# Window attention with the division on channels, and layer norms as one subtraction and one product

## The diff under test

The sums of the softmax are made by a new product of the probabilities with a 128x32 matrix of ones and zeros (`sums`), so that they stand on the same partitions as the channels. VectorE takes the reciprocal of the whole 128x392 tile and multiplies the attention's output with it where it stands, in PSUM; the projection's weights are spread over 128 rows to fit. Both transposes and both copies of ScalarE are gone. Four layer norms (1, 2, u, x) no longer take four operations of two scalars for each tile, but one subtraction of the mean over four tiles (GpSimd for 1, 2 and u, VectorE for x) and one product with the inverse deviation on VectorE. The "+1" of the first norm moves into ScalarE's split, and the low half of z moves from GpSimd to VectorE. All due times of the timetable are new, and the fillers are distributed anew (167 before, 208 after).

```diff
-    pe="""... o0 o1 o2 o3 oT onT proj z2T ...""",
-    dve="""... st1 mv1 z keA ve ...""",
-    act="""... pt0 pt1 pt2 pt3 os ot z2h z2t ...""",
-    pool="""w1lo bi0 bi1 r1 pw1 mm1 zl keB sub0 sub1 sub2 sub3 r2 pw2 x1b r3 pw3 ru pwu tu""",
+    pe="""... o0 o1 o2 o3 dn proj z2T ...""",
+    dve="""... st1 mv1 z zl keA ve ...""",
+    act="""... pt0 pt1 pt2 pt3 z2h z2t ...""",
+    pool="""w1lo bi0 bi1 r1 pw1 xc1 keB sub0 sub1 sub2 sub3 r2 xc2 pw2 x1b r3 pw3 ru xcu pwu tu""",
...
-    o0="o_kept:0 os", oT="o_ready:0 on", onT="oT_ready:0 ot", proj="x1_ready:0 x1",
+    o0="o_ready:0 on", dn="o_recip:0 rc", proj="x1_ready:0 x1",
...
-            def back(g):
-                take(pe, "oT", g)
-                now(pe, "o_kept", g)
-                for t in range(GT):
-                    last = pe.transpose(bank("oT", g)[0:TOK, 128 * t:128 * (t + 1)], os_[:, cols(t)], ident)
-                last.then_inc(S["o_back"], 1)
-
-            def oT(g):
-                take(pe, "onT", g)
-                now(pe, "o_ready", g)
-                transposes(lambda t: bank("onT", g)[0:C, cols(t)], lambda t: on[:, t, :], "oT_psum")
+            def denominators(g):
+                take(pe, "dn", g)
+                now(pe, "pT_ready", g)
+                for hp in range(HEADS // 2):
+                    last = pe.matmul(bank("dn", g)[32 * hp:32 * (hp + 1), 0:GTOK], sums[:, :, :].rearrange("p h d -> p (h d)"),
+                                     pt_full[:, :, hp, :], start=True, stop=True)
+                last.then_inc(S["den_psum"], 1)
...
+                dve.tensor_copy(sums[:, :, :], k("parity")[:, 0:2].unsqueeze(2).to_broadcast([128, 2, 2 * HD]))
...
-            def normalize(g, L, dst, tiles, signal):
-                now(dve, f"rstd_{L}", g)
-                for t in range(GT):
-                    last = dve.tensor_scalar(dst[:, t, 0:C], tiles(t), mv[L][:, g.j % 2, t, 0:1], rs[L][:, g.j % 2, t:t + 1],
-                                             ALU.subtract, ALU.mult)
-                last.then_inc(S[signal], 1)
+            def scaled(dst, L, scale):
+
+                return dve.tensor_tensor(dst[:, :, :], xc[L][:, :, :], scale.unsqueeze(2).to_broadcast([TOK, GT, C]), ALU.mult)
...
             def ln1n(g):
                 now(dve, "zlo_ready", g, -1)
-                now(dve, "mean_1", g)
-                for t in range(GT):
-                    last = dve.tensor_scalar(z[:, t, :], xg[:, g.j % XBUF, C * t:C * (t + 1)], less[:, g.j % 2, 1, t:t + 1],
-                                             rs["1"][:, g.j % 2, t:t + 1], ALU.subtract, ALU.mult)
-                last.then_inc(S["z_ready"], 1)
+                now(dve, "centred_1", g)
+                now(dve, "rstd_1", g)
+                scaled(z, "1", rs["1"][:, g.j % 2, :]).then_inc(S["z_ready"], 1)
...
             def heads_sum(g):
                 now(dve, "o_ready", g, -1)
-                now(dve, "o_back", g)
-                o = bank("oT", g)[0:TOK, :].rearrange("p (t h d) -> p t h d", t=GT, d=2 * HD)
-                dve.reciprocal(rz[:, :, :], o[:, :, :, HD]).then_inc(S["o_recip"], 1)
+                now(dve, "den_psum", g)
+                dve.reciprocal(rz[:, :], bank("dn", g)[:, 0:GTOK]).then_inc(S["o_recip"], 1)
 
             def heads_out(g):
-                now(dve, "oT_psum", g, -1)
+                now(dve, "proj_psum", g, -1)
+                now(dve, "o_psum", g)
                 now(dve, "o_recip", g)
-                o = bank("oT", g)[0:TOK, :].rearrange("p (t h d) -> p t h d", t=GT, d=2 * HD)
-                dve.tensor_tensor(on[:, :, :].rearrange("p t (h d) -> p t h d", d=HD), o[:, :, :, 0:HD],
-                                  rz[:, :, :].unsqueeze(3).to_broadcast([TOK, GT, HEADS, HD]), ALU.mult)\
-                    .then_inc(S["o_ready"], 1)
+                dve.tensor_tensor(ot[:, :], bank("o0", g)[:, 0:GTOK], rz[:, :], ALU.mult).then_inc(S["o_ready"], 1)
...
             def z2n(g):
                 now(dve, "z2lo_ready", g, -1)
-                normalize(g, "2", z2, lambda t: x1[:, t, :], "z2_ready")
+                now(dve, "centred_2", g)
+                now(dve, "rstd_2", g)
+                scaled(z2, "2", rs["2"][:, g.j % 2, :]).then_inc(S["z2_ready"], 1)
...
             def gpn(g):
                 now(dve, "xlo_ready", g, -1)
                 now(dve, "x_scale", g)
-                for t in range(GT):
-                    last = dve.tensor_scalar(xn[:, t, :], tu[:, g.j, C * t:C * (t + 1)], mv["x"][:, g.j % 2, t, 0:1],
-                                             v3[:, g.j % 2, 4, t:t + 1], ALU.subtract, ALU.mult)
-                last.then_inc(S["xn_ready"], 1)
+                now(dve, "centred_x", g)
+                scaled(xn, "x", v3[:, g.j % 2, 4, :]).then_inc(S["xn_ready"], 1)
+
+            def centre_x(g):
+                now(dve, "xn_ready", g, -1)
+                now(dve, "meanvar_x", g)
+                dve.tensor_tensor(xc["x"][:, :, :], tu[:, g.j, :].rearrange("p (t c) -> p t c", c=C),
+                                  mv["x"][:, g.j % 2, :, 0].unsqueeze(2).to_broadcast([TOK, GT, C]), ALU.subtract)\
+                    .then_inc(S["centred_x"], 1)
...
-            def mean_less(g):
...
-            def split_low(g):
-
-                now(pool, "zhi_ready", g)
-                pool.tensor_tensor(zhl[:, :, 1, :], z[:, :, :], zhl[:, :, 0, :], ALU.subtract).then_inc(S["zlo_ready"], 1)
+            def centre_1(g):
+
+                now(pool, "z_ready", g, -1)
+                now(pool, "meanvar_1", g)
+                pool.tensor_tensor(xc["1"][:, :, :], xg[:, g.j % XBUF, :].rearrange("p (t c) -> p t c", c=C),
+                                   mv["1"][:, g.j % 2, :, 0].unsqueeze(2).to_broadcast([TOK, GT, C]), ALU.subtract)\
+                    .then_inc(S["centred_1"], 1)
...
-            def keep_o(g):
...
-                copy(os_[:, :], bank("o0", g)[:, 0:GTOK], "o_kept")
-
-            def oT(g):
...
-                copy(ot[0:C, :], bank("onT", g)[0:C, 0:GTOK], "oT_ready")
...
-        wp=under(v[p0 + "proj_w"].T, line(v[p0 + "proj_b"])),
+        wp=spread(v[p0 + "proj_w"].T, v[p0 + "proj_b"]),
```

More of the change, by code:

```diff
@@ L476 @@
[L476 to L481 removed]
+    csum: 1916
@@ new lines @@
+    hot: 2006
+    eoff: 2788
+    zT: 3243 3527 4242 4743 8490 9540 10629 11896 13359 15260 16277 17725 19437 20456 22146 26362 30109 33140
+        34884 36312 39221 42578 44698 47587 49306 50971 54852 56570 60344 62155 64881 69272
+    k: 3392 3748 4553 5074 8796 9719 10858 12046 13924 15488 16473 17883 19596 20654 22645 28284 31550 33571
+        35872 38972 40673 44458 45843 48692 50767 53825 55258 58126 60951 64229 68283 69874
+    q: 3422 3878 4583 6217 8766 9689 10828 12272 13895 15518 17093 18000 19786 21116 27216 29206 31521 33499
+        36912 38942 41980 44428 45813 47869 50797 53855 55228 58156 61217 62694 67596 70272
@@ new lines @@
+    v: 3452 3908 4613 5458 8682 10543 10965 12524 15033 15404 16503 18897 19855 21482 28063 30576 31847 34808
+        38125 39240 43579 44790 46512 49776 52727 54132 56699 59967 61731 66797 69637 70144
+    s0: 3657 4270 5338 6330 9011 9968 11262 13195 14466 15849 17334 19355 20751 26279 28696 31063 31968 34911
+        37613 39930 43734 45499 47195 49899 52645 54656 57894 60210 62471 66434 69456 70711
+    s1: 3787 4462 5749 6825 9206 10050 11814 13277 14548 16588 17416 19695 20860 26722 29367 31236 33167 36082
+        38330 40582 44014 45881 47472 50458 53083 55452 58429 60676 63166 67295 69538 71333
@@ new lines @@
+    pT0: 5023 6060 7530 8601 10180 11463 13682 14826 16082 17641 19252 21017 24583 27892 30496 32268 34256 37477
+        40298 43144 45085 47421 49701 51707 54738 57253 60042 62028 64899 68821 70910 72777
+    pT1: 5104 6122 7615 8643 10221 11570 13847 14917 16124 17743 19492 21146 24691 27933 30538 32549 35216 38086
+        40495 44097 46299 47605 49852 51782 54780 57295 60084 62571 65419 68914 71128 72995
+    o0: 5162 6255 7668 8938 10517 12123 13820 15155 16822 18039 19465 22077 26536 28371 31448 33628 35962 39081
+        41718 44945 46720 48239 51068 52897 56150 58070 60371 63330 65800 69913 71562 73248
@@ new lines @@
+    o1: 5232 6421 8160 9102 10656 12243 14213 15239 16946 18065 20012 22210 26563 28398 31697 33655 36720 39108
+        42131 44971 46746 48266 51095 52994 56176 58097 60398 63902 66881 69939 71659 73275
+    pT2: 5252 6169 7739 8869 10260 12075 13971 14956 16296 17913 19549 21558 25548 27972 30652 32588 35321 38282
+        40534 44224 46440 47788 49982 51940 55047 57419 60123 62609 65613 68987 71233 73050
+    pT3: 5291 6282 7778 9158 10365 12195 14010 14995 16334 17952 19816 21596 25587 28778 30790 32693 35824 38412
+        41670 44380 46588 47969 50164 52119 55585 57458 60162 63249 65719 69026 71415 73126
@@ new lines @@
+    o2: 5429 6511 8222 9297 10746 12464 14233 15557 17024 18208 20155 22488 26583 28418 31787 33675 36810 39128
+        42151 44992 46766 48286 51115 53014 56196 58341 60418 63922 66902 69960 71739 73365
```

(181 more changed lines are left out.)

663 lines of the change are left out of this document (260 added, 403 removed).

## The program it belongs to

```python
# x: (32, 56, 56, 64); 8 heads of 8 channels, windows of 7 x 7, shift 3
y = ln(x, ln1_w, ln1_b)
win = windows(roll(y, (-3, -3)))                      # (B * 64, 49, 64)
q, k, v = split_heads(win @ qkv_w.T + qkv_b)
attn = softmax(q @ k.T * 8 ** -0.5 + bias + mask)
out = (attn @ v) @ proj_w.T + proj_b
x = x + roll(from_windows(out), (3, 3))
h = gelu(ln(x, ln2_w, ln2_b) @ fc1_w.T + fc1_b)
x = x + (ln(h, ln3_w, ln3_b) @ fc2_w.T + fc2_b)
t = x.reshape(32, 3136, 64)
u = ln(t)
q, k, v = split_heads(u @ W_qkv.T + b_qkv)             # 16 heads of 4 channels
kv = einsum("bhnd,bhne->bhde", ln_std(k), ln_std(v)) / 3136
t = t + gelu((q @ kv + u) @ W_proj.T + b_proj) + u
xn = ln(ln(t))                                         # the experts: the best 2 of 8
t = t + sum_of_best_2(weight * (gelu(xn_e @ W1 + b1) @ W2 + b2))
```

## Baseline

| | |
| --- | --- |
| time, median of 3 runs | 1042.37 us (1036.81 to 1043.93) |
| span of the profiled execution, slowest core | 1036.7 us (eight cores: 1028.4 to 1036.7) |
| TensorE busy | 920.9 us, 89% |
| VectorE busy | 825.5 us, 80% |
| ScalarE busy | 752.6 us, 73% |
| GpSimd busy | 645.6 us, 62% |
| ScalarE copies os and ot | 15.8 and 15.5 us |
| GpSimd: low half of z; the two small steps ahead of z | 22.6; 6.6 and 6.7 us |
| GpSimd, an operation over 98x256 elements | 708 to 747 ns |
| TensorE waits for the low half of z2, of u (VectorE) | 7.7, 6.9 us |

### Its profile

The page is one execution under the profiler, slowest core; times in us unless marked ns, Lnnn a source line. Parts: engine busy times, 40 slices in busy tenths (PEclk is TensorE's granted clock), DMA queues, the critical chain, the costliest instruction groups (busy, mean ns, idle before and its releaser), DMA issues. The chain is left out here.

```text
span 1036.7 us, 30330 instructions; the slowest of 8 cores (1028.4 to 1036.7 us)
## 1 busy us (share of the span) xinstructions
PE 920.9 (89%) x10011; PEld 607.6 (59%) x10011; DVE 825.5 (80%) x3344; ACT 752.6 (73%) x1526; POOL 645.6 (62%) x1102
## 2 busy tenths in 40 slices
PE   5757887988789999899889999898999999999998
PEld 2536776767646666565555666666556665554444
DVE  5457798899989888987887888998888987677551
ACT  1325585767788878798777888777887888967764
POOL 2696756567676567665755767675665665467432
PEclk9768998889899999999899999999999999999999
DMA  8100000000012101111011111110120012113221
GB/s 178 19 1 9 10 6 5 6 10 6 5 38 73 41 11 37 41 42 41 9 38 37 46 38 45 42 32 16 42 71 20 24 33 68 40 38 107 70 74 41
DMA packets 30854, 39.12 MB, mean 38 GB/s; under 512 B 7336, under 2 KB 30082, under 8 KB 30436
## 3 DMA queue, kind: packets, MB, share of 16 engines
q1 hardware_dynamic: 30700, 37.19, 13.5%
HBM read 33.49 MB, written 3.69 MB: 36 GB/s over the span
## 5 line engine op out<-in xcount | busy, mean ns | idle before, releaser
L1817 ACT ACTIVATE ht<-ps,packed 128x392 f32<-128x392 f32 x512 | 268.2, 591 | 38.6 <-PE ps L1099 28.1
L1109 PE MATMUL ps<-ht,we 128*64 128x392 f32 x1024 | 195.8, 506 | 2.6 <-ACT ht L1817 0.8
L1099 PE MATMUL ps<-xs,we_hi 128*128 128x392 f16 x512 | 170.1, 332 | 3.7 <-DVE tt L1337 1.3
L1099 PE MATMUL ps<-xs,we_lo 128*128 128x392 f16 x512 | 169.1, 330 | 0.0
L1565 POOL TENSOR_TENSOR sc<-sc,mx 113x392 f32<-113x392 f32 x128 | 109.1, 869 | 49.9 <-DVE mx L1285 49.4
L1464 DVE SCALAR_TENSOR_TENSOR yg<-ps,packed,gb 128x392 f32<-128x392 f32 x128 | 77.4, 618 | 42.9 <-PE ps L1109 29.8
L1109 PEld LDWEIGHTS ps<-ht,we 128*64 128x64 f32 x1024 | 64.1, 136 | 77.4 <-issue 61.2
L1537 POOL TENSOR_TENSOR rs<-ve,cs 98x4 f32<-98x4 f32 x96 | 99.4, 1035 | 14.0 <-DVE z L1256 1.1
L1654 ACT ACT_TABLE_LOAD x72 | 92.4, 1283 | 11.0 <-DMA packed<-in_wts 8.3
L1099 PEld LDWEIGHTS ps<-xs,we_hi 128*128 128x128 f16 x512 | 51.0, 100 | 55.6 <-ACT ht L1817 13.5
L952 PE MATMUL ps<-cs,pr 113*98 113x113 f32 x512 | 71.5, 285 | 11.0 <-DVE sc L1280 4.4
(11 more groups left out here) (205 smaller groups left out, 2262.9 us busy)
## 6 DMA issues: line engine op xcount, KB each, us to landing
gb<-gates SPq DMA_DIRECT2D x128, 196.0 KB, 3.7
out_y<-yo SPq DMA_DIRECT2D x32, 98.0 KB
xg<-in_x SPq DMA_DIRECT2D x29, 98.0 KB
bias<-in_rel SPq DMA_DIRECT2D x1, 1200.5 KB, 12.8
bias<-in_w SPq DMA_DIRECT2D x2, 512.0 KB
packed<-in_wts SPq DMA_DIRECT2D x1, 871.5 KB, 7.0
gb<-in_amask SPq DMA_DIRECT2D x2, 300.1 KB
we<-in_w SPq DMA_DIRECT2D x1, 512.0 KB
```

The source lines that it names most:

```text
L1099: last = pe.matmul(bank(f"in{b}", g)[:, 0:GTOK], we1[half][:, 128 * b:128 * (b + 1)], xs[:, g.j % 2, :], start=(half == 0), stop=(half == 1))
L1109: last = pe.matmul(bank(f"out{p}", g)[C * e:C * (e + 1), 0:GTOK], we2[:, b, :], ht[:, b % 8, :], start=(h == 0), stop=(h == 1), skip_group ...
L1817: act.activation(ht[:, b % 8, :], bank(f"in{b}", g)[:, 0:GTOK], ACT.Gelu, bias=be1[:, b:b + 1], scale=1.0 / WSCALE).then_inc(S["h_ready"], 1)
```

## Forecast, written ahead of the run

The prediction took TensorE to bound the kernel. From 1042 us it subtracted 16 us of TensorE's work and 10 and 7 us of its waits, giving 1009 us; allowing for part of the reciprocal's cost, it forecast 1013 us, between 988 and 1038.

## Measured

Run time went up by 0.59%.

The kernel after takes 1048.88 us against 1042.37 us (17 runs each); the ratio is 1.0059, with a 95% interval of 1.0040 to 1.0078. It is slower by 0.6%.

The account below looks back on a forecast made before the run.

Parts of the forecast that it names:

- the fillers: On TensorE: from 167 to 208 at 0.15 us each, 6 us more.
- the sum behind the forecast: Whole kernel: 1042 less 16 us of TensorE's work and 10 and 7 us of its waits, 1009 us.
- the way to the other side: On VectorE: a reciprocal costed per element takes about 2.2 us, 60 us more in all; kernel at 1046 us.
- The premise that another engine's time counts only where TensorE already waits for it: Steady stretch: TensorE binds, busy 282.3 of 300 us; other engines' savings count only where TensorE waits for them.
- TensorE's own work: On TensorE: 38 us of transposes lost, 16 us for the sums and 6 us of fillers gained, net 16 us less.
- the transposes: On TensorE: those back (20.6 us) and those of the divided output (17.6 us) go, 38.2 us less.
- The product for the sums: On TensorE: four products of 392 columns a group, at most 0.77 us, 24 us in 32 groups; estimated 16 us.
- The waits: TensorE's waits: 10 us for the divided output and 7 us for low halves of z2 and u go.
- the divided output: TensorE's waits for the divided output, 10.0 us, go.
- the low halves of z2 and u: TensorE's 15 us of waits for these halves fall by half, counted as 7 us.
- The norms: On VectorE: four products of about 0.38 us become one of about 0.5 us, four times a group, against added steps.
- The new order: Changed timetable: if it waits for the larger reciprocal each time, the kernel would take 1046 us.

Follow-up runs that it names:

- the norms alone: The kernel before with only the norm part of the change (low half of z on VectorE too), old attention and old order: 1023.71 us, ratio 0.9833.
- the reciprocal beside the attention: The kernel after with a copy for the reciprocal, and an unread reciprocal of constant weights behind the product with the attention's output: 1059.05 us, ratio 1.0156.

## Looking back

### Why the prediction was wrong

**The main cause.** The division on channels takes the reciprocal of a tile of 392 elements a partition where 32 were enough. It takes 2597 ns instead of 346 ns, 32 times, 72 us more on VectorE (83.1 against 11.1 us). VectorE's total hides it (825.5 us before, 819.9 us after): the norms alone save 40 us of busy time, and the same steps of VectorE are busy 36 us less in the new order than they were with the old timetable (819.9 against 856.1 us). With a copy (555 ns) in its place the kernel takes 982.01 us, 5.5% under the kernel before, where the whole change takes 1048.88 us, 0.6% over it. The 65 us that the copy saves on VectorE are worth 64 us of time. This is shown, and so is that VectorE's time in order is enough for it: with the copy and a reciprocal on unrelated data behind it (82.8 us, result unread) the kernel took 1059.05 us.

**The step that failed** is the sum behind the forecast (1009 us, from which 1013 us was forecast, between 988 and 1038 us). It valued VectorE's time at nothing but the waits already seen, because TensorE was the busier (282.3 of 300 us against 257.9), and gave the larger reciprocal no term; put beside a copy of the same tile, it cost 64 us of time. The reciprocal stood only in the way to the other side, at about 2.2 us each and 60 us in all, with 1046 us. The cost and its mechanism there were right (2.6 us each, 72 us in all, and an order in which others wait for it). That 1046 lies so near 1048.88 us is luck in part: it is 37 us over the 1009, without a working of its own, while the runs showed 67 us (by the medians) over 982. The sum without the reciprocal was 27 us too high; the norms explain some 10 us of that, and the rest was not split up. The evidence lay in the row of the kernel before, 346 ns for 32 elements against 554 ns for 392 of an addition. The Trainium skill, page "VectorE: DVE Perf Modes", section "First, the fixed hardware budget", says that the reciprocal is an iterated division with a repeat count of 8 and no Newton step; the trace agrees in kind, with 2597 against 555 ns for a copy of the same tile.
**The premise that another engine's time counts only where TensorE already waits for it** was wrong as well. Time that is added makes new waits. TensorE's fixed list waits wherever VectorE is late, and the shares (89% and 80%) are averages. TensorE waited 97 to 104 us for VectorE on the eight cores, 76 to 81 us before, and 59 to 65 us with the copy. Of the 97 to 104 us, 25 to 27 us are waits for the PSUM bank that the reciprocal reads, by steps that do not use its result. And TensorE then ran slower. The kernel after and the one with the copy have the same matmuls, and TensorE is busy 928.3 us in one and 890.8 us in the other, at mean granted clocks of 0.935 and 0.972. The Trainium skill, page "TensorE: Matmul & The Clock Gate", section "What's actually happening", names two levels, 1.2 GHz when idle and 2.4 GHz when busy; the traces agree as far as they show it, as the mean granted clock is lower where the waits are longer (0.972 with 80.9 us of them, 0.935 with 113.5 us).

**TensorE's own work: forecast 16 us less.** The 38.2 us of the transposes did go, and the fillers cost 6.8 us (32.6 against 25.8) where 6 were forecast. The product for the sums was put at 16 us, at most 24 us, and took 28.1 us. By these rows the work fell by 38.2 - 28.1 - 6.8 = 3.3 us. The bound was wrong: the 1024 records of the experts' product are two for each float32 product, so its 1.53 us per eight records is the price of four products, and the bound should have been 1.53 us a group. The 0.88 us measured (28.1 / 32) do show the overlap of four column groups. Busy time times mean clock, a rough way to take the clock out, gives 878.5 us before (920.9 x 0.954) and 868.0 us after (928.3 x 0.935), some 10 us of work less; the norms alone, which leave TensorE's work as it was, give 878.7 us (916.3 x 0.959). Either way it is less than the 16 us.

**The waits: forecast 17 us less.** TensorE's waits for the divided output were to go and rose from 10.0 to 16.1 us; those for the low halves of z2 and u were to fall by half and rose from 14.6 to 19.3 us (11.8 and 7.5). With the copy the first is 1.1 us; the second stays, at 22.0 us.

**The norms: right in direction, too small in worth.** One product over four tiles takes 0.51 to 0.59 us as forecast (0.5), and with the norms alone the kernel took 1023.71 us, 1.7% less than before. The forecast had no more than 7 us for them.

**The new order** was named as a risk, since it might wait for the reciprocal each time. It does wait: its timetable leaves, as an estimate, about 0.6 us for a reciprocal of 2.6 us. But the old order with the same new steps took 1105.96 us, 57 us more, a gain of the new order that the forecast had no term for. What an order made for 2.6 us would bring was not tried.

### What to carry to other kernels

Before a division is moved to another layout, count the elements of a partition that the reciprocal then sees: here 32 became 392, and each element more cost 6.25 ns. An addition from PSUM rose only from 412 ns over 256 elements to 554 ns over 392, 1.0 ns an element, so its price says nothing of the reciprocal's. In a kernel whose engines follow fixed lists, time on the second busiest engine can be worth as much as on the busiest (here 65 us less gave 64 us, and 82.8 us more gave 74 us); sum it, and do not read its worth from present waits. When a slow step reads PSUM, look for who is given its bank next: here TensorE stood 25 to 27 us for it. Before pricing a product from a group, check how many records one instruction of its type leaves (here two for a float32 product and one for a float32 transpose).

### What the runs showed of the hardware

The reciprocal's time is nearly all per element: from 346 ns at 32 to 2597 ns at 392 elements it rises by 6.25 ns an element ((2597 - 346) / 360), if a straight line is put through the two, and it is nearly the same from SBUF (2589 ns) as from PSUM. A copy of 128x392 from PSUM took 555 ns.

A float32 product of 392 columns into 32 columns of the array, four beside each other, took 0.88 us for the four (28.1 / 32); four into 64 columns, in pairs, took 1.54 us (197.5 us / 1024 x 8), both as means of the kernel after at a granted clock of 0.935.

The product of 98x256 with a broadcast scale from SBUF took 501 to 665 ns in these runs (501 ns in the run with the reciprocal beside the attention, 665 ns for norms 1 and 2 with the norms alone, 525 ns in the run with the copy). It is the same instruction; the cause was not tried.
